# A gated scan and a binary FFN: two gates' low parts and three bias additions by accumulating DMA, with all engines reordered

### What is the reference?

```python
h   = x * rsqrt(mean(x*x) + eps) * w_norm
u,z = split(h @ W_in.T); u = silu(u)              # 256 columns each
lam = sigmoid(u @ W_dt.T + b_dt)
s_t = lam_t * s_(t-1) + (1 - lam_t) * u_t         # scan over 256 tokens of a sequence
x1  = layernorm(x + (x + (s * silu(z)) @ W_out.T))
bw  = mean(|w|, axis=1) * sign(w)                 # for w1 (512x128) and w2 (128x512)
out = layernorm(x1 + (x1 + gelu(x1 @ bw1.T + b1) @ bw2.T + b2))
```

### What does the change do?

The low part of u for the gates of groups 2 and 3 no longer comes from VectorE. `u_hi` now holds the negative high part; SyncE copies u into `u_lo` by DMA, and GpSimd issues a DMA that accumulates `u_hi` onto it. The gate of group 3 goes in parts too, and the first products take a negated high part of W_dt (`wdt_nhi`, one more ScalarE step). For groups 0, 2 and 3 b2 is added to `x1` in place by an accumulating DMA that GpSimd issues once x1 has been transposed. GpSimd makes no layernorm offset for groups 1 and 3 any more; VectorE normalises more tiles and makes two of the `lam`. The order of the steps is another on every engine.

```diff
-    split_gate = {1, 2}
+    split_gate = {1, 2, 3}
+    split_by_dma = [2, 3]
-        x1b = v1
+        x1b = x1
-        v2 = sb("v2", [P, G, J, D])
+        v2 = v1
     # SyncE
+            for g, c in u_copies:
+                sp.wait_ge(chunk_taken, nth["u", g, c] + 1)
+                if g >= 2 and g - 2 in split_gate:
+                    sp.wait_ge(chunk_ready, read_last("l", g - 2))
+                sp.dma_start(u_lo[:, g % 2, c].bitcast(F32), u[:, g, c]).then_inc(u_copied[g][c], 16)
     # GpSimd
+            def accumulate_b2(g):
+                pool.wait_ge(b2_in, 16)
+                pool.wait_ge(turn_ready, turned("x1", g) + 1)
+                pool.dma_start(x1[:, g], b2_sb[:, None, :].to_broadcast([P, J, D]),
+                               accum_op=ALU.add).then_inc(x1b_ready[g], 16)
+            def u_low(g):
+                for c in range(C):
+                    pool.wait_ge(u_copied[g][c], 16)
+                    pool.wait_ge(uhi_ready[g][c], 1)
+                pool.dma_start(u_lo[:, g % 2].bitcast(F32), u_hi[:, g % 2].bitcast(F32),
+                               accum_op=ALU.add).then_inc(ulo_ready[g][0], 16)
             scale_of_w2()
+            u_low(2)
             inverse_deviation1(0)
             offset1(0)
+            u_low(3)
+            accumulate_b2(0)
             inverse_deviation1(1)
-            offset1(1)
             inverse_deviation1(2)
             offset1(2)
+            accumulate_b2(2)
+            inverse_deviation2(0, 0)
             inverse_deviation1(3)
-            offset1(3)
-            inverse_deviation2(0, 0)
+            accumulate_b2(3)
     # ScalarE
+                nc.scalar.activation(wdt_nhi[:], wdt_sb[:], ACT.Copy, scale=-1.0).then_inc(wdtnhi_ready, 1)
-                nc.scalar.activation(u_hi[:, g % 2, c], u[:, g, c], ACT.Copy).then_inc(uhi_ready[g][c], 1)
+                nc.scalar.activation(u_hi[:, g % 2, c], u[:, g, c], ACT.Copy, scale=-1.0).then_inc(uhi_ready[g][c], 1)
     # TensorE
+                for i, k in enumerate(sorted(range(C), key=lambda k: nth["u", g, k])):
+                    pe.wait_ge(uhi_ready[g][k], 1)
+                    nc.tensor.matmul(dst, wdt_nhi[:, k, at], u_hi[:, g % 2, k], start=(i == 0), stop=False)
+                    pe.wait_ge(wdtlo_ready, 1)
+                    nc.tensor.matmul(dst, wdt_lo[:, k, at], u_hi[:, g % 2, k], start=False, stop=False)
                 for k in range(C):
+                    if g in split_by_dma:
+                        pe.wait_ge(ulo_ready[g][0], 16)
-            project_gate(3, 1)
-            project_gate(3, 0)
+            project_gate_by_parts(3, 1)
+            project_out(2)
...
     # VectorE
+            lambdas(0, 0)
-            u_low(2, 1)
-            u_low(2, 0)
+            lambdas(2, 1)
+            layernorm1(0, 1)
+            layernorm1(1, 1)
             layernorm1(1, 0)
-            add_b2(0)
+            residual2(0, 0)
+            statistics2(0, 0)
+            residual1(3)
+            x1_low(2)
+            statistics1(3)
-            layernorm1(2, 1)
+            layernorm1(3, 0)
+            layernorm1(3, 1)
-            add_b2(3)
-            add_b2(2)
```

TensorE's order around the last stretch, before and after:

```diff
-ffn_out(0,0) turn_x1(2) ffn_out_high(1) ffn_out_low(1) ffn_in(2,0) turn_x1(3) ffn_in(2,3) ffn_in(2,2) turn_out(1,0)
-ffn_in(2,1) ffn_in(3,0) ffn_in(3,3) ffn_in(3,2) ffn_out(2,0) ffn_in(3,1) ffn_out(2,1) ffn_out(3,0..2)
+ffn_in(2,0) ffn_in(2,1) ffn_in(2,3) ffn_in(2,2) ffn_out_high(1) ffn_out_low(1) turn_x1(3) ffn_out(2,1) turn_out(1,0)
+ffn_in(3,1) ffn_in(3,3) ffn_in(3,0) ffn_in(3,2) ffn_out(2,0) ffn_out(3,0..2)
```

More of the change, by code:

```diff
@@ L28, in gated_scan_then_binary_ffn @@
     assert D == P and GT % SEQ == 0 and TOK % GT == 0
-    steps = [("u", 0, 0), ("u", 0, 1), ("z", 0, 0), ("z", 0, 1), ("l", 0, 0), ("u", 1, 0), ("u", 1, 1), ("l", 0, 1),
[4 rows of a table removed]
+    steps = [("u", 0, 0), ("u", 0, 1), ("z", 0, 0), ("z", 0, 1), ("l", 0, 0), ("u", 1, 1), ("u", 1, 0), ("l", 0, 1),
[4 rows of a table added]
     nth = {step: i for i, step in enumerate(steps)}
@@ L41, in gated_scan_then_binary_ffn @@
     PIECES = [[(0, 4)], [(0, 4)], [(0, 2), (2, 4)], [(0, 2), (2, 3), (3, 4)]]
-    STORES = [(0, [0]), (1, [0]), (2, [0]), (2, [1]), (3, [0]), (3, [1]), (3, [2])]
+    STORES = [(0, [0]), (2, [1]), (1, [0]), (2, [0]), (3, [0]), (3, [1]), (3, [2])]
     summed = [(3, 2)]
-    rows_order = [("a", 0, 0), ("s", 0, 0), ("s", 1, 0), ("s", 2, 0), ("s", 3, 0), ("y", 0, 0), ("y", 1, 0), ("y", 2,
-                  0), ("y", 2, 1), ("y", 3, 0), ("y", 3, 1), ("y", 3, 2)]
+    rows_order = [("a", 0, 0), ("s", 0, 0), ("s", 1, 0), ("s", 2, 0), ("y", 0, 0), ("s", 3, 0), ("y", 2, 1), ("y", 1,
+                  0), ("y", 2, 0), ("y", 3, 0), ("y", 3, 1), ("y", 3, 2)]
     assert len(rows_order) == G + 1 + sum(len(p) for p in PIECES)
@@ L57, in gated_scan_then_binary_ffn @@
     SCANS = 1
-    X1B = 1
+    X1B = 16
     JH = J // 2
@@ L64, in gated_scan_then_binary_ffn @@
     squares_by_vector = [0, 1, 2, 3]
-    split_gate = {1, 2}
+    split_gate = {1, 2, 3}
+    split_by_dma = [2, 3]
+    u_copies = [(g, c) for kind, g, c in steps if kind == "u" and g in split_by_dma]
     WARM = 10
-    offsets = [(1, 0, 0), (1, 1, 0), (1, 2, 0), (1, 3, 0), (2, 1, 0), (2, 2, 0), (2, 2, 1)]
+    offsets = [(1, 0, 0), (1, 2, 0), (2, 2, 1), (2, 1, 0), (2, 2, 0)]
     def unit(kind, g, piece=0):
@@ L154, in gated_scan_then_binary_ffn @@
         u_lo = sb("u_lo", [P, 2, C, GT], F32R)
+        wdt_nhi = sb("wdt_nhi", [P, C, INNER], F32R)
         t = sb("t", [P, 2, C, GT])
@@ L212, in gated_scan_then_binary_ffn @@
         wdtlo_ready = sem("wdtlo_ready")
+        wdtnhi_ready = sem("wdtnhi_ready")
         uhi_ready = {g: [sem(f"uhi_ready{g}_{c}") for c in range(C)] for g in split_gate}
+        u_copied = {g: [sem(f"u_copied{g}_{c}") for c in range(C)] for g in split_by_dma}
         ulo_ready = {g: [sem(f"ulo_ready{g}_{c}") for c in range(C)] for g in split_gate}
@@ L348, in _ @@
             scale_of_w2()
+            u_low(2)
             inverse_deviation1(0)
             offset1(0)
+            u_low(3)
+            accumulate_b2(0)
             inverse_deviation1(1)
-            offset1(1)
             inverse_deviation1(2)
             offset1(2)
+            accumulate_b2(2)
+            inverse_deviation2(0, 0)
             inverse_deviation1(3)
-            offset1(3)
-            inverse_deviation2(0, 0)
+            accumulate_b2(3)
+            inverse_deviation2(2, 1)
+            offset2(2, 1)
             inverse_deviation2(1, 0)
@@ L361, in _ @@
             offset2(2, 0)
-            inverse_deviation2(2, 1)
-            offset2(2, 1)
             inverse_deviation2(3, 0)
@@ L382, in split_dt, with split_dt_negated @@
                 nc.scalar.activation(wdt_hi[:], wdt_sb[:], ACT.Copy).then_inc(wdthi_ready, 1)
+            def split_dt_negated():
+                act.wait_ge(wdt_in, 16)
+                nc.scalar.activation(wdt_nhi[:], wdt_sb[:], ACT.Copy, scale=-1.0).then_inc(wdtnhi_ready, 1)
             def sign_w1():
@@ L503, in _ @@
             split_dt()
+            split_dt_negated()
             silu("u", 0, 0)
@@ L507, in _ @@
             x_high(1)
+            sign_w1()
             silu("z", 0, 1)
             sign_w2()
-            sign_w1()
             gate(0, 0)
+            scale_rows(3)
+            x_high(2)
+            silu("u", 1, 1)
             silu("u", 1, 0)
[L513 to L516, removed]
             u_high(1, 1)
             gate(0, 1)
+            u_high(1, 0)
+            lambdas(0, 1)
             silu("u", 2, 1)
-            lambdas(0, 1)
+            silu("u", 2, 0)
+            silu("z", 1, 0)
+            u_high(2, 0)
             u_high(2, 1)
-            scale_rows(3)
-            silu("z", 1, 1)
             gate(1, 1)
@@ L527, in _ @@
             gate(1, 0)
-            silu("z", 1, 0)
-            silu("u", 2, 0)
+            silu("z", 1, 1)
             lambdas(1, 0)
-            u_high(2, 0)
+            silu("u", 3, 0)
+            u_high(3, 0)
+            silu("u", 3, 1)
+            u_high(3, 1)
+            gate(2, 1)
+            gate(2, 0)
+            silu("z", 2, 1)
+            lambdas(2, 0)
+            layernorm1(0, 0)
             silu("z", 3, 0)
-            gate(2, 1)
+            silu("z", 2, 0)
             silu("z", 3, 1)
[L535 to L543, removed]
             x1_high(0)
@@ L547, in _ @@
             lambdas(3, 1)
-            layernorm1(1, 1)
+            gelu(0, 1)
+            gelu(0, 0)
+            gelu(0, 3)
+            gelu(0, 2)
             gate(3, 0)
@@ L551, in _ @@
             lambdas(3, 0)
[L552 to L555, removed]
+            layernorm1(2, 0)
+            layernorm1(2, 1)
+            gelu(1, 0)
+            gelu(1, 3)
+            hidden_high(1, 0)
+            hidden_high(1, 3)
+            x1_high(2)
             gelu(1, 1)
-            gelu(1, 0)
+            gelu(1, 2)
             hidden_high(1, 1)
-            gelu(1, 3)
```

(141 more changed lines are left out.)

### Where does the old version spend its time?

How to read it: one execution, slowest core, us unless ns; L and a number is a source line. 1 busy time by engine, 2 the same in 40 slices (tenths; PEclk the granted TensorE clock), 3 DMA queues, 4 the chain that set the end, 5 groups by cost and what they waited for, 6 DMA issues and landing times. The chain is left out here.

```text
span 67.7 us, 1292 instructions
## 1 busy us (share of the span) xinstructions
PE 61.6 (91%) x360; PEld 50.3 (74%) x360; DVE 57.5 (85%) x170; ACT 51.8 (77%) x98; POOL 23.1 (34%) x44
## 2 busy tenths in 40 slices
PE   4998999999999999999699999999998999999600
PEld 4994994757888968888344799799985769999500
DVE  0088999999999999999996999999999796656960
ACT  5135569999999965793999899999489999693400
POOL 5153418500000000495077000046943502756740
PEclk9999999999999999999999999999999999999998
DMA  0889999000000000000000000000000005006143
GB/s 0 209 211 332 292 328 285 11 0 5 0 10 0 0 0 0 0 5 0 0 0 0 0 0 0 10 0 0 0 0 0 5 0 165 0 0 191 46 134 94
DMA packets 7190, 3.95 MB, mean 58 GB/s; under 512 B 912, under 2 KB 6928, under 8 KB 7184
## 3 DMA queue, kind: packets, MB, share of 16 engines
q1 hardware_dynamic: 6896, 3.87, 19.9%
q10 hardware_dynamic: 288, 0.00, 0.2%
HBM read 2.82 MB, written 1.05 MB: 57 GB/s over the span
## 5 line engine op out<-in xcount | busy, mean ns | idle before, releaser
L315 POOL TENSOR_TENSOR rstd<-mv,minus_half 128x4 f32<-128x4 f32 x4 | 6.4, 1606 | 26.1 <-DVE mv L932 26.1
L406 ACT ACTIVATE hid<-wide,b_sb,alpha 128x512 f32<-128x512 f32 x16 | 11.3, 790 | 0.7 <-PE wide L697 0.7
L712 PE MATMUL rows<-bw2T,hid 128*128 128x128 f32 x96 | 11.4, 276 | 0.0
L712 PEld LDWEIGHTS rows<-bw2T,hid 128*128 128x128 f32 x96 | 11.1, 192 | 0.4 <-issue 0.3
L908 DVE TENSOR_TENSOR_SCAN s<-lam,s 128x512 f32<-128x512 f32 x8 | 9.7, 1213 | 0.0
L320 POOL TENSOR_TENSOR rstd<-mv,minus_half 128x2 f32<-128x2 f32 (+2 forms) x7 | 5.8, 827 | 7.8 <-DVE mv L983 7.8
L679 PEld LDWEIGHTS rows<-wout_sb,z 128*128 128x128 f32 x64 | 7.6, 192 | 0.5 <-issue 0.2
L679 PE MATMUL rows<-wout_sb,z 128*128 128x128 f32 x64 | 7.8, 275 | 0.0
L664 PE MATMUL wide<-u,wdt_sb 128*128 128x512 f32 x16 | 7.4, 592 | 0.0
L695 PE MATMUL wide<-x1T_hi,sign 128*128 128x512 f32 x16 | 7.2, 448 | 0.0
L406 ACT ACTIVATE t<-wide,half_bdt 128x512 f32<-128x512 f32 x8 | 5.8, 722 | 1.4 <-PE wide L655 1.4
(11 more groups left out here) (94 smaller groups left out, 137.0 us busy)
## 6 DMA issues: line engine op xcount, KB each, us to landing
x_sb<-in_x SPq DMA_DIRECT2D x3, 256.0 KB, 4.8
w_sb<-in_w SPq DMA_DIRECT2D x2, 256.0 KB, 5.4
out_y<-v SPq DMA_DIRECT2D x2, 256.0 KB, 2.3
out_y<-v SPq DMA_DIRECT2D x3, 128.0 KB, 1.8
x_sb<-in_x SPq DMA_DIRECT2D x2, 128.0 KB, 2.6
win_sb<-in_W_inT SPq DMA_DIRECT2D x2, 128.0 KB, 2.9
wdt_sb<-in_W_dtT SPq DMA_DIRECT2D x1, 256.0 KB, 4.0
w1T_sb<-in_w1T SPq DMA_DIRECT2D x1, 256.0 KB, 5.1
```

The lines of the kernel that those rows point to most:

```text
L315: nc.gpsimd.tensor_tensor(rstd1[:, g], mv1[:, g, :, 1], minus_half[:], ALU.pow).then_inc(rstd1_ready, 1)
L406: nc.scalar.activation(dst, wide[i % BANKS][:], func, **more).then_inc(chunk_taken, 1)
L712: last = nc.tensor.matmul(dst[:, j - a], hid[:, g % 2, c, j * P:(j + 1) * P], bw2T[:, c], start=(c == 0 and not residual), stop=(c == HC - 1))
```

### How fast was the old version?

| | before |
|---|---|
| time, median of 3 runs | 69.93 us (69.8 to 70.14) |
| the profiled execution's own time | 69.76 us |
| span of the trace | 67.7 us |
| busy in the span: TensorE, VectorE, ScalarE, GpSimd | 61.6, 57.5, 51.8, 23.1 us |
| VectorE busy in 8 to 24, 24 to 36, 36 to 44, 44 to 52 us | 15.91 of 16, 12.00 of 12, 7.31 of 8, 7.96 of 8 |
| TensorE busy in 24 to 36, 52 to 62 us | 11.38 of 12, 10.00 of 10 |
| share of the chain that ended last: VectorE, TensorE, GpSimd | 16%, 15%, 6% |

### Did it help?

The edit cost 1.1% of the run time.

| | before | after |
|---|---|---|
| time, median of 8 runs each | 70.05 us (69.8 to 71.0) | 70.71 us (70.44 to 72.3) |
| ratio to the kernel before, 95% interval | | 1.0106 (1.0077 to 1.0136) |
| the profiled execution's own time | 69.76 us | 70.99 us |
| span of the trace | 67.7 us | 69.2 us |
| busy: TensorE, VectorE, ScalarE, GpSimd | 61.6, 57.5, 51.8, 23.1 us | 61.6, 57.0, 50.4, 26.4 us |

The kernel became 1.1% slower; 1.2% faster was forecast. Some executions of either kernel are disturbed and longer, and the ratios leave them out. The two spans differ by 1.5 us, but 0.6 us of that lies at the start: the first gate begins at 10.81 us instead of 10.18, and the load of W_dt landed after 4.6 us instead of 4.0.

A forecast was written before the change was run, and what follows sets the result against it. The prediction took VectorE, busy from 8 to 52 us, then TensorE's gapless last stretch as the bound. VectorE's sum hardly falls; TensorE ends about 0.8 us earlier with an unchanged tail: 69.1 us, range 67.9 to 70.4.

The forecast's parts named there:

- VectorE would be freed of two low parts and three additions: VectorE, 8 to 52 us: loses five steps, 3.3 us; gains two lambdas, about 0.6 us each, and six layernorm tiles, 2.0 us.
- u's low part would be in time: Between last u and its gate: copy plus accumulation about 5 us, at 2.3 us per 256 KB, against 7 to 8 us.
- this way to the other side: Accumulating DMAs hold GpSimd over 1 us, land late; gates of groups 2 and 3 wait about 1 us, reciprocal deviations queue: 71.0 us.
- TensorE would have 9.8 us left behind group 3's x1: TensorE's last stretch: 9.8 us instead of 11.9, started about 1.3 us later, so ending about 0.8 us earlier; tail unchanged.
- the statistics of group 3: VectorE's statistics of group 3, now behind residual2 and statistics2 of group 0: expected 2 to 3 us later than before.
- Group 3's gate in parts would save 0.7 us of TensorE: TensorE at group 3's gate: twelve matmuls, 2.8 us, instead of the plain gate's about 3.5 us; saves about 0.7 us.
- GpSimd held by the issues: GpSimd: each accumulating DMA holds it over 1 us, so reciprocal deviations queue behind; part of the about 71.0 us case.

### Why was the prediction wrong?

The forecast missed by 1.6 us (69.1 against 70.71 us). Group 2's gate waiting for the accumulating DMA accounts for 0.64 us of it, shown by a run; about 1.0 us lies in the sum for TensorE's last stretch, read from a trace without that wait.

**VectorE would be freed of two low parts and three additions, at the price of other steps.** Right in kind: VectorE came about 1 us earlier to the gating of group 1. It then lost 1.23 us waiting.

**u's low part would be in time: about 5 us for copy and accumulation against 7 to 8 us of TensorE's other work.** This is the step that failed, and the main cause of the slowdown. The room was judged rightly: TensorE wanted the low part 7.1 us after the last u. But the prediction priced the accumulation as a plain 256 KB store, 2.3 us. The copies took about that (2.4 us in the median), but the accumulation takes 512 KB in one DMA, waits for the later copy, holds GpSimd 1.1 us in issuing, and lands 5.3 us after the issue began: from the ready u to the usable low part it was 27.6 - 19.3 = 8.3 us. So the gate's last products came 1.2 us late, 1.1 us of which TensorE stood idle. With only that wait taken away (the products reading the high part, all DMAs still running) the time fell from 1.0106 to 1.0014 of the kernel before, 0.64 us. About 0.7 of the 5.3 us go with an instruction load that lay across this accumulation, which is argued from the traces; without it the low part would still have been late. The prediction had named this way to the other side and gave it about 71.0 us, near what came, with a chance of 0.19 for slower by over 0.5%; of the waits that it names there, only group 2's came in the changed kernel.

**TensorE would have 9.8 us left behind group 3's x1, and would start that 1.3 us later; so it ends 0.8 us earlier.** Miscounted, and this is why no gain is left even without the wait. In the kernel with group 2's wait taken away, 63.93 - 53.49 = 10.4 us are left, and x1 of group 3 is transposed at 53.49 instead of 51.82, 1.67 us later. The first is 0.6 us more than forecast, the second 0.4 us: together 1.0 us, which turns the 0.8 us of gain into the 0.2 us of loss that this kernel's trace shows.

The 0.6 us are a slip in reading the order. The prediction moved four matmul pairs of group 2 and `ffn_out_low` ahead of the transposes of group 3; but in the kernel before `ffn_in(2,0)` and `ffn_out_low(1)` already stood ahead of `turn_x1(3)`, and only three pairs stood behind it. 11.9 us less six matmuls of 0.23 us gives 10.5, and 10.4 was measured.

The 0.4 us: the statistics of group 3 start at 49.32 instead of 46.17 us, 3.2 us later where 2 to 3 were forecast, and the way from them to the transposes is 1.5 us shorter than before (4.17 instead of 5.65 us). In the chain ahead of those transposes stand the second accumulation, for which group 3's gate waits 0.43 us, and the layernorm of group 2, which ScalarE can only begin when GpSimd has made its offset; what each is worth in time wasn't tested. With all low-part DMAs and waits gone the kernel stood at 0.9948 (0.9902 to 0.9995) by its shorter executions, and level with the kernel before by the median of all: at most about 0.5% was to be had, not 1.2%.

**Group 3's gate in parts would save 0.7 us of TensorE.** From its first product to the next instruction the two gates take 36.42 - 34.94 = 1.48 and 41.53 - 40.08 = 1.45 us, 2.9 us in all; the plain ones took 36.80 - 33.76 = 3.04 us, not the 3.5 us of the forecast. That saved about 0.1 us by the records; the plain products overlap more than was allowed for in their mean of 592 ns.

**GpSimd held by the issues.** The risk was named; as such it didn't decide. Leaving out the three additions of b2, which hold GpSimd 1.3 us each, made nothing faster: with group 2's wait away as well, that kernel took 70.41 us, beside 70.23 us with the additions.

### What carries over to other kernels?

An addition given to a DMA takes load off an engine but puts a latency in its place, here 4 to 6 us from issue to landing plus the copy ahead of it; count that latency from the last input to the first reader, price it by an accumulating transfer of that size, not by a store, and look at it in more than one execution, for it varied by over a microsecond here. Where VectorE is freed in one place and TensorE then waits in the next, the freed time comes back as idle time of the freed engine: read its order of time right behind the place. And before counting on a shorter rest behind a late step, list that rest step by step from both orders, at the prices of the rows; 0.6 us were lost here to steps that had never stood behind it, three quarters of the hoped-for gain.

### What did the hardware show?

**An accumulating DMA moves half of what a plain copy does with the DMA engines as busy.** Stretches of the changed kernel (busy time of each engine with instructions, granted clock, mean busy share of the 16 DMA engines, GB/s), first in SyncE's plain copies, then in the accumulation:

```profile
20.00:21.00 1.00, 1.00 (x6) 0.83 (x5) 1.00 (x3) 1.00 (x3) 0.00 (x0) 1.00 0.98 369
...
24.00:26.00 2.00, 2.00 (x12) 1.66 (x11) 2.00 (x4) 1.02 (x3) 0.00 (x0) 1.00 1.03 197
```

Between 24 and 26 us little but the accumulation runs; the engines are busy all the time (1.03 by the profile's count) at 197 GB/s, where the copies moved 369 GB/s at a share of 0.98. Each byte is counted once in both. The Trainium skill, "DMA: Bandwidth & Descriptors", section "Anatomy of one DMA — SWDGE (gpsimd) path", has a fit of 2.0 us plus the bytes at 436 GB/s for a DMA issued by GpSimd; an estimate from it would be 3.2 us for 512 KB and 2.6 us for 256 KB. The trace doesn't agree for accumulating ones: 5.3 and 4.6 us for 512 KB, 4.2 us for 256 KB.

**A GpSimd step waits for the end of a VectorE scan.** From the changed kernel's order of time, VectorE and GpSimd:

```profile
43.56 0.23 POOL L338 TENSOR_SCALAR neg<-mv 128x4 f32<-128x4 f32 x1
43.81 1.21 DVE L946 TENSOR_TENSOR_SCAN s<-lam,s 128x512 f32<-128x512 f32 x1
43.87 1.15 POOL L341 TENSOR_TENSOR shift<-neg,rstd 128x4 f32<-128x4 f32 x1
```

The shift of group 0, of the same shape, took 0.20 us at 30.44, while VectorE stood idle. This one, of group 2, starts 0.06 us after a scan and ends with it, at 45.02. In the kernel before the negation of group 3, 1.26 us against 0.23 here, lies over three subtractions of VectorE (47.73 to 49.62) in the same manner. The Trainium skill, "SBUF — State Buffer", section "Who interferes with whom", says that a VectorE instruction with two SBUF inputs contends with a GpSimd instruction that reads SBUF; the scan and the subtractions have two such inputs, and the trace agrees. So a 0.2 us step of GpSimd in a chain costs 0.2 or 1.2 us by what VectorE happens to run.
